# A graph network's third layer: the edge tile two units ahead instead of three, and TensorE's order in a unit

## What was changed

`AHEAD` becomes 2. In a unit TensorE now does: edge transposes, second layer of the last pair's second group, edge products, node transposes, first layer of the first group, message product, second layer of the first group, first layer of the second group. VectorE multiplies gate and message right after the chain, and takes `first_sum` ahead of the last sums. ScalarE does the output normalizations a unit later but at the unit's start, and the copy to `msgrow` ahead of the second hidden activation. SyncE stores the tile of the same unit (before: of the unit before) after the loads of node rows and edge attributes, then reads the offsets and issues the block loads.

```diff
--- before.py
+++ after.py
@@ -42,7 +42,7 @@
 TILE = P * J
 TILES = -(-E // TILE)
 UNITS = BODY // 2
-AHEAD = 3
+AHEAD = 2
 STAGED = AHEAD + UNITS
 assert TILES == PAIRS and AHEAD >= 2
 
@@ -709,6 +709,10 @@
                         ins = v.scalar_tensor_tensor(norm1[:, sa, j, :], y[:, sa, j, :], moments[:, j:j + 1, 1], gamma[:, 0, :], ALU.subtract, ALU.mult)
                     ins.then_inc(C["w"], 1)
                 scales.end()
+                if tile and not C["any"]:
+                    dve.wait_ge(C["half"], unit_upto(*tile))
+                    v.scalar_tensor_tensor(msgT[:], gate[:], 1.0, half_msg[:], ALU.add, ALU.mult).then_inc(C["msgT"], 1)
+                    stage_tile(unit_at(r, u, -STAGED), C)
                 if last:
                     if gone:
                         dve.wait_ge(C["out"], upto(*member(gone, 1)))
@@ -717,22 +721,19 @@
                     for j in range(J):
                         ins = v.scalar_tensor_tensor(y2[:, sa, j, :], norm1[:, sa, j, :], mine["rstd"][:, j:j + 1], xin[a[1]][:, j, :], ALU.mult, ALU.add)
                     ins.then_inc(C["y2"], 1)
+                    dve.wait_ge(C["y2"], upto(*a))
+                    row_stats(y2[:, sa], other["stats"][:, 1, 0], C["stats2"])
                     dve.wait_ge(C["normed"], unit_upto(*last))
                     v.tensor_tensor(norm1[:, sb_], norm1[:, sb_], gamma[:].to_broadcast([P, J, D]), ALU.mult).then_inc(C["wb"], 1)
-                    dve.wait_ge(C["y2"], upto(*a))
-                    row_stats(y2[:, sa], other["stats"][:, 1, 0], C["stats2"])
+                if pair:
+                    first_sum(member(pair, 0), other["stats"][:, 0, 0])
+                if last:
                     dve.wait_ge(C["wb"], unit_upto(*last))
                     v.tensor_tensor(y2[:, sb_], norm1[:, sb_], xin[b[1]][:], ALU.add).then_inc(C["y2"], 1)
                     dve.wait_ge(C["y2"], upto(*b))
                     row_stats(y2[:, sb_], other["stats"][:, 1, 1], C["stats2"])
-                if tile and not C["any"]:
-                    dve.wait_ge(C["half"], unit_upto(*tile))
-                    v.scalar_tensor_tensor(msgT[:], gate[:], 1.0, half_msg[:], ALU.add, ALU.mult).then_inc(C["msgT"], 1)
-                    stage_tile(unit_at(r, u, -STAGED), C)
-                if pair:
-                    first_sum(member(pair, 0), other["stats"][:, 0, 0])
-                    if after:
-                        build(member(after, 0), C)
+                if pair and after:
+                    build(member(after, 0), C)
 
             def layers(A, B, C):
                 if A["any"]:
@@ -837,13 +838,16 @@
                 run(pe, step, 0, 2)
 
             def step_c(C, r, u):
-                tile, pair, after = unit_at(r, u, -AHEAD), unit_at(r, u, 0), unit_at(r, u, -1)
+                tile, pair, after, last = unit_at(r, u, -AHEAD), unit_at(r, u, 0), unit_at(r, u, -1), unit_at(r, u, 1)
                 if C["any"]:
                     tile = None
 
                 def nodes(g):
 
                     pe.wait_ge(C["in"][g[1] // 2], 16 * 2 * (g[0] + 1))
+                    if not isinstance(g[0], int) or number(*g) > 0:
+
+                        pe.wait_ge(C["xTs"], number(*g))
                     for j in range(J):
                         ins = te.transpose(by_j(banks[4])[:, j, :], xin[g[1]][:, j, :], ident)
                     ins.then_inc(C["xT"], 1)
@@ -891,9 +895,8 @@
                         for j in range(J):
                             ins = te.transpose(by_j(banks[b])[:, j, :], rows[s][:, j, :], ident)
                         ins.then_inc(C["edgeT"], 1)
-                if pair:
-                    first_layer(member(pair, 0), 0)
-                    nodes(member(pair, 1))
+                if last:
+                    second_layer(member(last, 1), 1)
                 if tile:
                     pe.wait_ge(C["edges"], unit_number(*tile) * 3 + 1)
                     te.matmul(by_j(banks[3]), weights["Ws"][:], srcT[:], start=True, stop=False)
@@ -903,17 +906,18 @@
                     te.matmul(by_j(banks[3]), weights["Wd"][:], dstT[:], start=False, stop=True).then_inc(C["logits"], 1)
                     te.matmul(by_j(banks[0]), weights["Wm"][:], srcT[:], start=True, stop=True).then_inc(C["gatemm"], 1)
                 if pair:
-                    second_layer(member(pair, 0), 0)
-                    first_layer(member(pair, 1), 1)
-                if after:
-                    nodes(member(after, 0))
+                    nodes(member(pair, 1))
+                    first_layer(member(pair, 0), 0)
                 if tile:
                     pe.wait_ge(C["msgT"], unit_upto(*tile))
                     for j in range(J):
                         ins = te.matmul(by_j(banks[1])[:, j, :], msgT[:, j, :], weights["W1g"][:], start=True, stop=True)
                     ins.then_inc(C["msgmm"], 1)
                 if pair:
-                    second_layer(member(pair, 1), 1)
+                    second_layer(member(pair, 0), 0)
+                    first_layer(member(pair, 1), 1)
+                if after:
+                    nodes(member(after, 0))
 
             def layers(A, B, C):
                 for L in (A, B):
@@ -923,7 +927,7 @@
                     rows_stored(pe, L)
                 if C["any"]:
                     edge_sums(C)
-                run_units(pe, lambda r, u: step_c(C, r, u), AHEAD, 0)
+                run_units(pe, lambda r, u: step_c(C, r, u), AHEAD, 1)
 
             run_layers(pe, layers)
 
@@ -988,7 +992,7 @@
                     a.activation(half_msg[:, 0, 0:ROWS], banks[0][:, 0:ROWS], ACT.Identity, bias=half_bm[:, 0:1], scale=0.5).then_inc(L["half"], 1)
 
             def step_c(C, r, u):
-                tile, pair, after, old = unit_at(r, u, -AHEAD), unit_at(r, u, 0), unit_at(r, u, -1), unit_at(r, u, 2)
+                tile, pair, after, old = unit_at(r, u, -AHEAD), unit_at(r, u, 0), unit_at(r, u, -1), unit_at(r, u, 3)
                 if C["any"]:
                     tile = None
 
@@ -1006,43 +1010,46 @@
                 def normed_of(i, rows):
                     if old:
                         g = member(old, i)
-                        normed(g, 1, C, y2[:, g[1] % SLOTS], LN[u % 2], C["out"], unit_number(r, u), rows)
-
-                def first_normed():
+                        normed(g, 1, C, y2[:, g[1] % SLOTS], LN[(u + 1) % 2], C["out"], unit_number(r, u) - 1, rows)
+
+                def first_normed(rows):
                     if last := unit_at(r, u, 1):
                         s = member(last, 1)[1] % SLOTS
-                        act.wait_ge(C["chain"], unit_number(r, u) * LINKS)
-                        for j in range(J):
+                        if 0 in rows:
+                            act.wait_ge(C["chain"], unit_number(r, u) * LINKS)
+                        for j in rows:
                             c = J + j
                             ins = a.activation(norm1[:, s, j, :], y[:, s, j, :], ACT.Identity, bias=LN[u % 2]["off"][:, c:c + 1], scale=LN[u % 2]["rstd"][:, c:c + 1])
-                        ins.then_inc(C["normed"], 1)
+                        if J - 1 in rows:
+                            ins.then_inc(C["normed"], 1)
 
                 if tile:
                     for n, (into, b) in enumerate(((srcT, 0), (attT, 2), (dstT, 1))):
                         act.wait_ge(C["edgeT"], unit_number(*tile) * 3 + n + 1)
                         a.copy(into[:], by_j(banks[b])).then_inc(C["edges"], 1)
-                if pair:
-                    hidden(member(pair, 0), 0)
-                    nodes(member(pair, 1), 1)
-                first_normed()
+                normed_of(0, range(J))
+                normed_of(1, range(J))
                 if tile:
                     act.wait_ge(C["logits"], unit_upto(*tile))
                     a.activation(gate[:], by_j(banks[3]), ACT.Tanh, bias=half_gate_bias[:, 0:1], scale=0.5)
                     act.wait_ge(C["gatemm"], unit_upto(*tile))
                     a.activation(half_msg[:], by_j(banks[0]), ACT.Identity, bias=half_bm[:, 0:1], scale=0.5).then_inc(C["half"], 1)
-                normed_of(0, range(J))
-                normed_of(1, range(2))
+                if pair:
+                    nodes(member(pair, 1), 1)
+                first_normed(range(2))
+                if pair:
+                    hidden(member(pair, 0), 0)
+                first_normed(range(2, J))
+                if tile:
+                    act.wait_ge(C["msgmm"], unit_upto(*tile))
+                    if before := unit_at(r, u, 2 - AHEAD):
+
+                        act.wait_ge(C["msgs"][before[1]], 16 * (before[0] + 1))
+                    a.copy(msgrow[tile[1] % 2][:], by_j(banks[1])).then_inc(C["msg"], 1)
                 if pair:
                     hidden(member(pair, 1), 1)
                 if after:
                     nodes(member(after, 0), 0)
-                normed_of(1, range(2, J))
-                if tile:
```

(54 more changed lines are left out.)

## The computation

```python
# layers A, B:  h = relu(relu((h + segment_sum(h[src], dst)) @ W1 + b1) @ W2 + b2)
# after them:   e = layernorm(x + h)
gate_logits = e[src] @ Ws + bs + (e[dst] @ Wd + bd) + (a @ Wa + ba)
msg = jax.nn.sigmoid(gate_logits) * (e[src] @ Wm + bm)
agg = jax.ops.segment_sum(msg, dst, num_segments=e.shape[0])
h = jax.nn.silu(jnp.concatenate([e, agg], axis=-1) @ W1 + b1)
upd = h @ W2 + b2
x1 = e + upd
y = (x1 - mu) * jax.lax.rsqrt(var + LN_EPS) * gamma + beta
out = layernorm(e + y)
```

## Where the time went without the edit

| what | value |
|---|---|
| median of 3 runs | 1455.69 us |
| profiled execution, its own time | 1456.56 us |
| its span in the trace | 1454.7 us |
| PE busy over the span | 1298.0 us (89%) |
| DVE, ACT, POOL busy | 79%, 61%, 63% |
| 1200 to 1400 us (layer C): PE, DVE, ACT, POOL busy | 199.57, 185.28, 160.59, 99.44 us |
| granted TensorE clock, 1200 to 1400 us | 1.00 |
| layer C: message store to landing, median (least, most) | 3.2 us (2.1, 4.6) |
| layer C: loads of node rows (256 KB) to landing, median | 4.0 us |
| second layers of the last units start at | 1411.02, 1423.04, 1435.36 us |

### Its profile

One profiled execution on the slowest core, in us unless ns is written; L12 is line 12 of the kernel. 1 busy time (PEld: TensorE's weight loads), 2 busy tenths in 40 slices (PEclk: granted clock), 3 DMA queues, 4 the chain that ended last, 5 costly groups with the idle time before them and its releaser, 6 DMA issues.

```text
span 1454.7 us, 32656 instructions
## 1 busy us (share of the span) xinstructions
PE 1298.0 (89%) x7761; PEld 1015.1 (70%) x7761; DVE 1143.7 (79%) x4244; ACT 883.9 (61%) x1864; POOL 923.7 (63%) x958
## 2 busy tenths in 40 slices
PE   1599999999789999999982899999999999999983
PEld 0487777777668787777762677777777777777762
DVE  5365665665559999999992299999999999999996
ACT  0133333333337777777783478877778888777865
POOL 5577777777477777777745777666666666666200
PEclk9999999999999999999995999999999999999996
DMA  5476666666478888888854566666666666666531
GB/s 78 129 214 206 203 204 205 203 204 206 146 233 247 267 274 266 273 266 269 267 186 124 176 185 204 207 210 206 205 207 193 206 199 197 205 205 206 163 127 64
DMA packets 208617, 292.20 MB, mean 201 GB/s; under 512 B 47242, under 2 KB 93136, under 8 KB 208566
## 3 DMA queue, kind: packets, MB, share of 16 engines
q1 hardware_dynamic: 165558, 229.09, 46.9%
q0 software_dynamic: 30400, 62.37, 17.8%
q10 hardware_dynamic: 12608, 0.20, 0.6%
HBM read 201.92 MB, written 89.60 MB: 200 GB/s over the span
## 4 chain that ended last, share of the span: by engine, by line
PE 44%; DVE 21%; issue 11%; DMA 11%; POOL 6%; ACT 4%; DVEq 1%; SPq 1%; ACTq 0%; POOLq 0%
PE bank L816 5%; DMA x<-outt 5%; PE bank L879 5%; DVE stats L532 5%; POOL xsrc L1066 4%; DMA xsrc<-in_x,index 4%; PE bank L868 4%; PE bank L835 4%; PE bank L854 4%; PE bank L824 3%; PE bank L913 3%; PE bank L892 3%; PE bank L819 2%; ACT outt L952 2%; DVE sel L525 2%
## 5 line engine op out<-in xcount | busy, mean ns | idle before, releaser
L952 ACT ACTIVATE outt<-ysum,off,rstd 128x128 f32<-128x128 f32 x784 | 322.4, 485 | 80.3 <-DMA x<-outt 66.9
L1066 POOL DMA_INDIRECT xsrc<-h,index x270 | 267.5, 991 | 95.6 <-issue 70.2
L1066 POOL DMA_INDIRECT xsrc<-in_x,index x270 | 256.2, 949 | 94.2 <-issue 70.1
L1066 POOL DMA_INDIRECT esrc<-x,index x196 | 188.1, 960 | 170.6 <-DVE index L516 88.1
L525 DVE TENSOR_SCALAR sel<-consts,dst_local 128x188 f32<-128x188 f32 (+6 forms) x1026 | 284.4, 317 | 0.6 <-issue 0.2
L816 PE MATMUL bank<-sel,xsrc 128*128 128x188 f32 (+6 forms) x1368 | 226.4, 305 | 51.8 <-DMA xsrc<-in_x,index 34.0
L816 PEld LDWEIGHTS bank<-sel,xsrc 128*128 128x128 f32 x1368 | 205.7, 192 | 59.8 <-issue 55.9
L1066 POOL DMA_INDIRECT edst<-x,index x196 | 193.6, 988 | 59.7 <-issue 59.7
L532 DVE BATCH_NORM_STATS2 stats<-ysum 128x6 f32<-128x256 f32 x588 | 222.5, 420 | 5.0
L967 ACT ACTIVATE hid<-bank,col_b1a 128x512 f32<-128x512 f32 x98 | 67.4, 688 | 229.5 <-PE bank L824 229.5
L636 DVE COPY hT<-bank 128x512 f32<-128x512 f32 x98 | 67.8, 692 | 137.7 <-PE bank L819 137.7
(11 more groups left out here) (134 smaller groups left out, 2476.3 us busy)
## 6 DMA issues: line engine op xcount, KB each, us to landing
xin<-in_x SPq DMA_DIRECT2D x98, 256.0 KB, 3.6
xin<-h SPq DMA_DIRECT2D x98, 256.0 KB, 3.3
xres<-in_x SPq DMA_DIRECT2D x98, 256.0 KB
xin<-x SPq DMA_DIRECT2D x98, 256.0 KB, 4.1
h<-outt SPq DMA_DIRECT2D x97, 256.0 KB
x<-outt SPq DMA_DIRECT2D x97, 256.0 KB
out_dram<-outt SPq DMA_DIRECT2D x97, 256.0 KB, 2.2
xsrc<-msgs SPq DMA_DIRECT2D x342, 64.0 KB
```

What stands on the lines that cost most here:

```text
L952: last = a.activation(outt[u % SLOTS][:, j, :], value[:, j, :], ACT.Identity, bias=ln["off"][:, c:c + 1], scale=ln["rstd"][:, c:c + 1])
L1066: g.indirect_dma_start(dest, None, rows, bass.IndirectOffsetOnAxis(ap=index, axis=0)).then_inc(done, 16)
```

## Expected

The prediction took TensorE, busy 199.57 of 200 us in the third layer's middle, as the bound. From 1455.7 us, fill, drain, one more full unit and first pair gave -8, the loop +3: 1451 us, range 1440 to 1472 us.

## Measured

The edit cost 0.82% of the run time.

The changed kernel takes 1466.1 us (median of five runs) against 1455.69 us before in the same comparison: a ratio of 1.0082, 95% interval 1.0056 to 1.0108. It is slower by 0.8%. The profiled execution took 1465.31 us, with a span of 1462.7 us.

A forecast was written before the change was run, and what follows sets the result against it.

The forecast's parts named there:

- TensorE is the bound, and reordering can only remove the short waits inside a unit: Middle of the third layer: TensorE busy 199.57 of 200 us; waits of about 0.15 us a unit, at most 9 us.
- One fill unit less: Start of the third layer: with the tile two units ahead, one fill unit less saves 10.5 us.
- The 2 us that the first pair was to wait for its blocks: First pair: its message blocks come just ahead of their use, which takes back about 2 us of the gain.
- One drain unit less: End of the third layer: one drain unit less saves about 12.2 us.
- The loop from the message product over store, offset reads and block loads: Third layer's units: 12.4 to 12.9 us against about 12.4 us of matmuls; likeliest 12.65 us, costing 3 us.
- the feared landing of 3.5 us: Block loads landing after 3.5 us or more: units of 13.1 us, TensorE waits at block sums, time near 1472 us.
- one full unit more: Third layer: one more unit is a full one, adding 12.6 us.

The follow-up runs named there:

- two cuts: Changed kernel with edge offsets not read (block loads from fixed places), 1460.69 us; with one Newton step less, 1460.47 us; with both, 1441.36 us.

## Looking back

### Why the prediction was wrong

It forecast 1451 us and the kernel took 1466.1 us, slower where faster was the likelier case. The main cause of the measured loss is the new order of work. With the new orders alone and the tile still three units ahead the kernel took 1467.3 us, 1.0086 of before: by the profiles the third layer (layer C) grew by almost 10 us, 4.0 in the full units and 5.6 behind the last tile. Moving the tile to two units ahead on top of that gave back 3.1 us of layer C by the profiles, too little to tell the times of the two kernels (1467.3 and 1466.1 us) apart. The loop through DRAM that was feared took back most of what the shorter fill and drain gave: 5.5 us in the full units and about 3 us behind the last tile (an estimate: 61.7 us there, against 72.6 us less one unit of 13.7 us). The tile two units ahead with the old orders was not run.

- **TensorE is the bound, and reordering can only remove the short waits inside a unit: this step failed first.** TensorE was busy 199.57 of 200 us, but the unit was as long as a loop through VectorE: second layer, sums, a scale chain of small dependent operations, gate x message, message product. The chain works out a reciprocal square root in three rounds, its Newton steps; leaving one out in the kernel before brought the unit from 12.66 to 12.42 us and the time to 1441.6 us. The short waits were forecast at 0.15 us a unit. That was the wait before the product, 0.15 us on average; the product itself took another 0.10 us more than with the shorter chain. The new order puts gate x message right behind the chain and the product soon after the sums; the wait before the product did not shrink but grew, to 0.29 us on average (0.45 us in every second unit), and the unit to 12.75 us. Over 45 units that is 4.0 us lost where up to 9 were to be won. (0.15 us in some 46 units would have been 7 us, not 9.)
- **The Trainium skill, Perfetto Trace Analysis, section "Identifying the Most-Contended Engine"**, says that matmul busy time is a poor measure of distance to the roofline, as matmuls are pipelined, and that the busy share of weight loads is a good one. The trace agrees: from 1000 to 1200 us, matmul busy time rose only from 199.41 to 200.00 us (0.3%) with the shorter chain, weight loads from 148.14 to 150.91 us (1.9%), and the unit became 1.9% shorter.
- **One fill unit less, forecast at 10.5 us: right**, 10.2 us. The 2 us that the first pair was to wait for its blocks did not come: its sums started 0.86 us after the matmuls with the upper half of W1 (W1x) ahead of them, the undisturbed distance.
- **One drain unit less, forecast at 12.2 us: failed.** The stretch from the last tile to the end shrank by 5.3 us. Its units changed in length, which the sum had not asked. ScalarE does two normalizations, which wait for the scale chain, ahead of the hidden activation; without a tile TensorE has nothing else to do and waits 4.4 us. With the orders alone, the end grew by 5.6 us. Doing the activation first in those units alone, on top of the new orders with the tile three ahead, took the time from 1.0086 to 1.0026 of before. With the tile two ahead, the first of these units also waits 5.0 us for message blocks, as the last store landed only after 6.5 us.
- **The loop from the message product over store, offset reads and block loads, forecast to set a unit of 12.65 us: right in kind, too small.** The loop's wait and that before the product together gave 12.86 us. With the offset reads replaced by fixed places (the same loads, of other rows) it was 12.74 us, so the loop costs 0.12 us a unit, 5.5 us in all, where 3 us were forecast. The forecast started from 12.58 us, the length of one unit; the mean before was 12.66 us, against which 12.65 us would have been no loss at all. Its terms, with 0.49 us for each load, add up to 12.5 to 13.5 us and not to 12.4 to 12.9, and two of them were mis-sized in opposite ways. The stretch from the store's issue to the first load was 5.64 us in one unit and 5.5 us in the median, not the 4.58 us taken from the kernel before; the landing of the loads took 2.1 us in that unit, not 2.5 to 3, so the feared landing of 3.5 us, with units of 13.1 us, did not come.

The sum as it came out, in layer C: fill -10.2, one full unit more +12.7, new orders in the full units +4.0, loop +5.3 (46 times the step from 12.75 to 12.86 us, near the 5.5 us of the fixed offsets), end -5.3, together +6.5 us. The forecast had -10.5, +12.6, 0, +3, -12.2 and +2 for the first pair. The same change would not have paid much even without waits in the full units: with fixed places for the block loads and one Newton step less the changed kernel's layer took 652.1 us (1441.4 us in all), and that of the kernel before with one Newton step less 653.5 us (1441.6 us in all).

The other 1.5 us of the profiles' difference lie before layer C, and the medians differ by 2.4 us more than the profiles. No run isolates that part.

### What to carry to other kernels

An engine that is busy all the time can still be paced by a loop through another engine; follow the loop once around before saying that an order of work costs nothing, and look at who released the first instruction after each hand-over. If two loops have nearly the same length, cutting one shows little: here two cuts gave 0.12 and 0.03 us a unit alone and 0.43 us together. Cut both in one run. When the number of leading or trailing units changes, work out those units in the new order: an order that hides a wait behind other work lays it open where that work has ended.

### What the runs showed of the hardware

- Reading seven offsets from SBUF into registers of SyncE, with the register work around each read, took 4.58 us in the kernel before (0.65 us each); a single read took 0.26 to 0.27 us in most cases and up to 1.33 us. Reads over 0.5 us were 10 of 342 there and 74 of 342 in the changed kernel, where they follow the message store at once; no run isolates why. They count in no busy time, and still they stood in the path between a store and the loads behind it.
- A store of 256 KB landed after 3.2 us (median) and not under 2.1 us in the kernel before. The Trainium skill, DMA: Bandwidth & Descriptors, section "Anatomy of one DMA — SWDGE (gpsimd) path", gives about 2.0 us of fixed cost per DMA and the bytes at 436 GB/s on top, for the path of GpSimd; worked out from it, an estimate, 256 KB take 2.6 us. The stores here were issued by SyncE: the least landing lies under that figure and the median above it.
- The store of the last tile, 212 KB from 106 partitions, took 6.5 us, though it is smaller. The trace shows it on two of the 16 DMA engines (DMA share 0.13): in the changed kernel with the block loads from fixed places it went out as 106 pieces of 2048 bytes and 84 ns each, at most 13 in 0.5 us, with two semaphore writes behind them, where a full store has 128 pieces, up to 96 in 0.5 us, and sixteen such writes. No run changed its shape.
- Behind a long wait TensorE also ran slower. In the changed kernel it had idled 5.0 us before 1421.9 us; from 1423 to 1429 us the granted clock was 0.50, half speed (1.2 GHz) in place of full (2.4 GHz), and the two W1x matmuls at 1426.8 us took 1.92 us, where those at 1415.9 us had taken 1.02 us:

```profile
1423.00:1429.00 6.00, 5.22 (x19) 3.94 (x18) 2.59 (x5) 1.45 (x3) 0.00 (x0) 0.50 0.31 108
```
